# Unread TensorE products in the waits of a graph layer and expert kernel

**Profile.** The page is one execution under the profiler, slowest core; times in us unless marked ns, Lnnn a source line. Parts: engine busy times, 40 slices in busy tenths (PEclk is TensorE's granted clock), DMA queues, the critical chain, the costliest instruction groups (busy, mean ns, idle before and its releaser), DMA issues. The chain is left out here.

```text
span 2164.4 us, 48986 instructions
## 1 busy us (share of the span) xinstructions
PE 2062.2 (95%) x12045; PEld 1902.3 (88%) x12045; DVE 1751.2 (81%) x5464; ACT 1513.7 (70%) x3900; POOL 1418.9 (66%) x3348
## 2 busy tenths in 40 slices
PE   6999999999999999999999999999999999667897
PEld 5998899999999999999999999999999999556775
DVE  5788888888888888888888888888888887666786
ACT  4777777777777777777777777777777777355564
POOL 2556666666666666666666666666666666546676
PEclk9999999999999999999999999999999999889998
DMA  7011111311111111111111111111111111156674
GB/s 193 26 32 50 41 46 50 113 48 43 46 50 46 50 42 50 50 50 50 42 50 50 50 47 45 47 50 46 47 45 47 50 46 36 50 187 204 221 254 144
DMA packets 94361, 153.45 MB, mean 71 GB/s; under 512 B 17621, under 2 KB 70875, under 8 KB 94082
## 3 DMA queue, kind: packets, MB, share of 16 engines
q1 hardware_dynamic: 75972, 99.61, 15.8%
q0 software_dynamic: 17408, 50.62, 6.1%
q10 hardware_dynamic: 704, 0.10, 0.0%
HBM read 96.11 MB, written 57.32 MB: 71 GB/s over the span
## 5 line engine op out<-in xcount | busy, mean ns | idle before, releaser
L423 PE MATMUL bank<-wT_hi,own_hi 128*128 128x384 f32 x1536 | 514.0, 335 | 1.6 <-ACT bank L632 1.6
L425 PE MATMUL bank<-wT_hi,own_lo 128*128 128x384 f32 x1536 | 514.7, 335 | 0.0
L424 PE MATMUL bank<-wT_lo,own_hi 128*128 128x384 f32 x1536 | 513.8, 335 | 0.0
L437 PE MATMUL bank<-own_hi 128*128 128x512 f32 x768 | 324.6, 423 | 6.2 <-ACT bank L646 6.0
L653 ACT ACTIVATE bank<-bank,sum_own 128x384 f32<-128x384 f32 x256 | 141.5, 553 | 236.7 <-issue 195.0
L439 PE MATMUL bank<-own_hi,own_lo 128*128 128x512 f32 x768 | 302.1, 393 | 0.0
L438 PE MATMUL bank<-own_lo,own_hi 128*128 128x512 f32 x768 | 299.4, 390 | 0.0
L423 PEld LDWEIGHTS bank<-wT_hi,own_hi 128*128 128x128 f32 x1536 | 288.9, 188 | 2.0 <-ACT bank L632 1.9
L425 PEld LDWEIGHTS bank<-wT_hi,own_lo 128*128 128x128 f32 x1536 | 288.9, 188 | 0.0
L424 PEld LDWEIGHTS bank<-wT_lo,own_hi 128*128 128x128 f32 x1536 | 288.8, 188 | 0.0
L1191 POOL TENSOR_TENSOR own_lo<-hT,own_hi 128x384 fp32r<-128x384 f32 x256 | 260.7, 1018 | 18.9 <-ACT own_hi L699 18.5
(11 more groups left out here) (211 smaller groups left out, 5803.0 us busy)
## 6 DMA issues: line engine op xcount, KB each, us to landing
tok<-buckets SPq DMA_DIRECT2D x72, 388.0 KB
x_in<-in_x_dram SPq DMA_DIRECT2D x128, 192.0 KB, 2.6
x_res<-in_x_dram SPq DMA_DIRECT2D x128, 192.0 KB, 2.4
adj_in<-in_adj_dram SPq DMA_DIRECT2D x128, 64.0 KB, 2.6
buckets<-pads SPq DMA_DIRECT2D x9, 388.0 KB
out_dram<-out_rows,row_ids POOLq DMA_INDIRECT x144
buckets<-rows,dest_words POOLq DMA_INDIRECT x128, 2.8
w_top<-in_L_ffn_w_dram SPq DMA_DIRECT2D x2, 768.0 KB
```

Source lines behind the costliest of these rows:

```text
L423: pe.matmul(o, hi, w_hi(l, m, c), start=False, stop=False, skip_group_check=True)
L424: pe.matmul(o, hi, w_lo(l, m, c), start=False, stop=False, skip_group_check=True)
L425: last = pe.matmul(o, lo, w_hi(l, m, c), start=False, stop=(c == C - 1), skip_group_check=True)
L437: pe.matmul(own_bank[:], hi, own_w_hi, start=False, stop=False, skip_group_check=True)
```

**Timings so far.**

- time, median of 3 runs: 2173.13 us (2173.09 to 2186.53)
- the profiled execution's own time: 2166.11 us, span 2164.4 us
- busy: TensorE, VectorE, ScalarE, GpSimd: 95%, 81%, 70%, 66% of the span
- mean granted TensorE clock: 0.986
- granted clock under 1.00 near the places of the change: from 44 to 47.5 us; from 1877 to 1908 us
- last TensorE step of the first part ends: 1894.97 us
- last steps of VectorE and GpSimd of the first part end: 1895.5 us
- VectorE's memsets of the second part end: 1902.7 us
- first token loads issued: 1899.77 us

**Reference program.**

```python
def _digcn_forward(h, adj, ...):            # B, S, D = 128, 128, 384; two layers
    u = einsum('bid,bjd->bij', h, h) / temper
    a = softmax(u); delta = a * adj
    attn = delta / (delta.sum(-1, keepdims=True) + 1e-10)
    hl, hs, hr = h @ wl.T + b_l, h @ ws.T + b_s, h @ wr.T + b_r
    ctx = (attn * upper) @ hl + diag(attn) * hs + (attn * lower) @ hr
    return relu(layernorm(ctx) * g + beta)

def _ffn(x, ...):                           # 16384 tokens, 8 experts, R = 64
    routes = argmax(softmax((x @ enc_w + enc_b) @ sw_w + sw_b))
    h = gelu(x @ w1[routes] + b1[routes])
    return (h @ w2[routes] + b2[routes]) * route_prob_max

x = x + _digcn(_layernorm(x), adj, ...)
x = x + _ffn(_layernorm(x), ...)
```

**Modification.** Products of the identity with a weight tile, or with itself, are added to TensorE's program. Nothing reads what they write. Six stand behind the turn of the weights and eight ahead of the first self products, all into the score bank; twelve stand at the end of the first part, into the self bank; forty of 128 columns stand in the second part, behind TensorE's waits for the table and for the memsets, ahead of the first turn.

```diff
+                    def keep_busy(count):
+
+                        for _ in range(count):
+                            pe.matmul(score_bank[:, 0:D], ident_r[:], wT_hi[:, 0, 0, 0, :], start=True, stop=True)
+
                     assert C == 3
                     pe.wait_ge(ident_made, 1)
                     turn_h((0, 0, 0), 0)
                     for l in range(L):
                         turn_weights(l)
+                    pe.wait_ge(wT_hi_made, 1)
+                    pe.wait_ge(ident_r_made, 1)
+                    keep_busy(6)
                     open_banks()
                     turn_h((1, 0, 1), 1)
+                    keep_busy(8)
                     own_products((0, 0, 0), 0, 0)
                     steps(pe, step)
...
                     pe.wait_ge(table_done, 3)
                     pe.matmul(twice_of, per_tile["twice_wide"][0:TILES, :], ident[0:TILES, 0:TILES], start=True, stop=True
                               ).then_inc(table_turned, 1)
+                    for _ in range(12):
+                        pe.matmul(own_bank[:, 0:D], ident_r[:], wT_hi[:, 0, 0, 0, :], start=True, stop=True)
...
+                    def keep_busy(count):
+
+                        for _ in range(count):
+                            pe.matmul(y_banks[1][:, 0:P], ident_r[:], ident_r[:], start=True, stop=True)
+
...
                     pe.wait_ge(tiles_ready, 2)
                     words = read_words(pe)
                     pe.wait_ge(ones_set, 3 * GELUS)
+                    keep_busy(40)
                     tiles(pe, step)
```

**Predicted.** The prediction took TensorE, at full clock, to bound the kernel's long middle. Its terms, 0.3 + 3.3 + 1.5 - 2, gave about +3 us, hence 2175 us, range 2165 to 2186.

**Effect.** Run time stayed within half a per cent, up by 0.31%.

The changed kernel took 2183.66 us (median of 42 runs, 2169.76 to 2196.55) against 2177.0 us (median of 42 runs, 2166.82 to 2189.9) for the kernel before. The ratio is 1.0031, with a 95% interval of 1.0018 to 1.0044: 6.7 us slower, between 3.9 and 9.6. It lies in the forecast range, but the forecast sum of +3 us is less than half of the measured difference.

The account below looks back on a forecast made before the run.

Parts of the forecast that it names:

- forecast sum of +3 us: Whole kernel: 0.3 at the start, 3.3 and 1.5 at the seam, less 2 for full clock: about +3 us.
- the dip near 44 us: Clock dip at 44 to 47.5 us, costing some 11 products 0.14 us more each, 1.5 us; expected to stay.
- seam term: Between the two parts: twelve products last 3.8 us from 1894.97 us, opening the second part up to 3.3 us later.
- early term: At the start: six products fit the first gap, eight just fit the second; cost 0 to 0.3 us.
- term for the forty: Behind the second part's memsets: forty products last 2.1 to 4.3 us, delaying the turn up to 2 us; 1.5 summed.
- gain of 2: First two tiles' products of the second part, 1904.7 to 1909 us, run at full clock, gaining about 2 us.
- The forecast's way to a faster kernel: The seam hides the twelve products altogether and both clock dips go: -1.5 - 2, about 2169.5 us.

**Why the change made the kernel slower, and where the forecast fell short.**

The main cause: the forty 128-column products ahead of the first turn of the expert part lengthened the only way into that part by 8.35 of their 8.79 us. From the last table product to the first turn it was 9.77 us before, 18.45 us with the change, 18.12 us with the forty alone, and 10.10 us with everything but the forty. The measured times, as ratios to the kernel before, agree: the whole change 1.0031 (1.0018 to 1.0044), the forty alone 1.0035 (1.0017 to 1.0053), everything but the forty 0.9987 (0.9967 to 1.0007).

Point by point:

- **The early six and eight cost 0 to 0.3 us and buy nothing; the dip near 44 us stays.** Right. The two idle stretches that they fill kept their length, 1.16 us in both kernels for the first, and from the first opening product to the first self product 3.12 us before and 3.13 us after. The clock still fell to 0.50 for some 3 us behind 43 us, under the same products. The idle time ahead of that dip, at the router's set-up, was not touched.
- **The twelve at the end of the first part open the second 3.3 us later.** Wrong, by a factor of ten. They cost 0.3 us. The forecast took all engines to be done with the first part at 1895.5 us, so that whatever the twelve lasted beyond that would be paid, and VectorE's wait of 3.08 us was read as one for TensorE's queue. But GpSimd's closing step, a DRAIN, ran until 1898.2 us in the kernel before, 3.2 us beyond TensorE's last product, and the twelve ran beside it. Without the twelve the memset begins 3.5 to 3.6 us after the last table product, with them 3.8 to 4.3 us, each time 0.37 to 0.38 us behind the last of them. That products gate the seam once they outlast GpSimd's step was shown with twenty-four: they ended 5.67 us after the last table product, GpSimd's step 3.3 us after it, and the memset came 0.38 us behind the products.
- **The forty last 2.1 to 4.3 us.** Wrong, by a factor of two: 8.79 us, 0.215 us for each. That term counted the columns streamed, 128 at 1.2 GHz being 0.107 us. But the trace has a weight load with each, 40 in 8.61 us. Thirteen products of 384 columns, 4992 columns against 5120, took 4.06 us, the last 0.7 us of it with the clock up. The Trainium skill (TensorE: Matmul & The Clock Gate, sections Back-to-back issue gap and LDWEIGHTS (loading the stationary operand)) gives N / 1.2 ns between isolated products of N columns at the lower clock and P / 1.2 ns for a weight load of P columns, 107 ns for 128, and warns that in a stream of pairs both set the spacing. The trace at the lower clock agrees with the sum of the two, an estimate of 0.213 us, and not with the first alone. At the full clock twenty such pairs took 2.42 us, 0.12 us each, little more than the page's figure for the load alone. The kernel before had the price in its own rows, where twelve transposes of 128 columns began at 1904.74 us and the next group at 1907.33 (timeline of TensorE before): 2.59 us for twelve, 0.216 us each.

```profile
1907.33 1.75 PE L1460 MATMUL bank<-n2T,w_pick 128*128 128x256 f32 x6
```

- **They overlap the wait for the rows, so that they cost up to 2 us, 1.5 in the sum.** This step missed most: they cost 8.35 us. It took TensorE to be free from the end of the memsets at 1902.7 us until the turn at 1904.7. The rows were ready at 1904.2 us, but TensorE itself was not free before 1904.6: until then it read the nine expert words into its registers. In every kernel it began its first product 6.0 to 6.4 us after VectorE's first memset, if that product stood behind the reading of the nine expert words. With thirteen products moved ahead of the wait for the memsets they still began 6.22 us after it. With twenty put ahead of the reading they began 0.08 us before it, and the first turn came no later than without them (10.30 us against 10.10). The 9.77 us of idle time was thus 3.6 us of seam and some 6 us of reading words, and held some 0.1 us of free time behind the words. ScalarE reads the same nine words, until 1903.46 us, and began its first rows at 1903.51; what the second part would gain if neither had to read them there was not tried.
- **The first two tiles at full clock give back 2 us.** Wrong on both counts. The clock wasn't up: it was at 0.50 through the forty, with other data streamed too, and rose at about 1916.8 us, under the first hidden products of 256 columns. And it would be worth less: with thirteen wide products ahead, the clock was at 1.00 at the first turn, and from there to the first output product it took 7.87 us instead of 8.57. The first twelve transposes took 1.3 us less (1.47 against 2.78), but TensorE then stood 1.05 us waiting for ScalarE's rows ahead of the third tile's turn, where it had stood 0.48 us before.

So the forecast sum of 3.1 us held a seam term too large by 3.0, an early term too large by up to 0.3, a term for the forty too small by 6.85 (8.35 against 1.5), and a gain of 2 that didn't come: 3.1 - 3.0 - 0.3 + 6.85 + 2 = 8.65. That is near the 8.7 us measured up to the first turn, and it lies inside the interval of the whole time, 3.9 to 9.6 us. The seam's error hid part of the other two. The forecast's way to a faster kernel, that the seam hides the twelve and both dips of the clock go, came true in its first half only. The mechanism was wrong where it mattered, and that the time fell into a range of 21 us was partly luck.

What stays open: whether the rest of the second part takes up a late start. From the first turn to the end of the span it took 259 us to 277 us in nine profiled executions, in no order that the changes explain; what sets this spread was not taken apart. Against everything but the forty, a start later by 2.1 us (twenty-four products at the seam) and one later by 4.8 us (thirteen wide products ahead of the wait for the memsets) didn't show in the whole time: the intervals end at +0.7 and +3.5 us, so they leave the full delay out. Yet thirteen wide products behind the memsets, with a start 4.3 us later, came out slower by 0.26% (0.06 to 0.46). So a late start is not paid one for one in every kernel, and what the forty cost in the whole time rests on the two comparisons with and without them, not on the stretch alone. And why the clock stayed low under forty narrow products and rose under thirteen wide ones was not taken apart further.

**What to carry to other kernels.**

Before filling an idle stretch of an engine, find out whether the engine is waiting or is busy with instructions that the busy times don't count, such as the reading of words into registers or the step that closes a block: the name of the last releaser doesn't say it, but the trace's records of those instructions do. Here filler work put ahead of those instructions was hidden (the first turn 0.2 us later with twenty products) and filler behind them was paid nearly in full (8.35 of 8.79 us). Price a stream of small products from a group of the same shape in the trace, weight load included, and not from the columns. And ask first what the clock can give: here 0.7 us up to the first output product, in a kernel of 2177.

**What the runs showed of the hardware that I had not expected.**

- Forty back-to-back 128-column products, each with its weight load, kept the granted clock at 0.50 for 8.8 us, with the identity or with weights streamed. The clock rose only at about 1915.6 to 1916.8 us in the three traces, under the transposes or the hidden products behind them. Thirteen of 384 columns, begun at 1905.3 at 0.50, saw it rise at about 1908.7 us. Once up, it did not fall under twenty narrow ones (2.42 us, 0.12 us each), and came down in the idle time after them.
- GpSimd's closing DRAIN took 6.1 to 6.2 us in all nine traces and ended 2.7 us behind GpSimd's last step in the kernel before. It set the seam of the two program parts there, and hid some 3 us of TensorE's products; longer products set the seam themselves, and the first work behind it came 0.38 us after their end.
- Reading nine words into TensorE's registers took 6.1 us in the kernel before, 0.68 us for each, and held its later products back, while products issued before it ran beside it.
